# A macaron block on one core: the last sequence in halves, repeated waits dropped, identity products in the opening

**Profiler page.** How to read it: one execution, slowest core, us unless ns; L and a number is a source line. 1 busy time by engine, 2 the same in 40 slices (tenths; PEclk the granted TensorE clock), 3 DMA queues, 4 the chain that set the end, 5 groups by cost and what they waited for, 6 DMA issues and landing times.

```text
span 246.6 us, 6711 instructions
## 1 busy us (share of the span) xinstructions
PE 228.7 (93%) x2454; PEld 169.6 (69%) x2454; DVE 203.6 (83%) x509; ACT 158.2 (64%) x306; POOL 135.1 (55%) x239
## 2 busy tenths in 40 slices
PE   0796899999999999999999999999999999999891
PEld 0475677576766776786686687678679697779670
DVE  3589779987899698779979877688987897888895
ACT  3333546789997896848879768856884866323330
POOL 4722766727555755726784764473454954562424
PEclk9999599999999999999999999999999999999997
DMA  6800010732651251250170143100063000001002
GB/s 203 306 0 1 4 42 21 201 104 64 164 139 43 74 141 45 75 143 4 47 197 18 45 126 89 45 0 3 18 160 107 3 0 3 19 5 44 1 24 64
DMA packets 18864, 17.20 MB, mean 70 GB/s; under 512 B 1808, under 2 KB 18320, under 8 KB 18832
## 3 DMA queue, kind: packets, MB, share of 16 engines
q1 hardware_dynamic: 18112, 15.15, 22.4%
q10 hardware_dynamic: 720, 1.63, 1.8%
HBM read 3.14 MB, written 1.05 MB: 17 GB/s over the span
## 4 chain that ended last, share of the span: by engine, by line
PE 77%; DVE 13%; DMA 4%; issue 3%; ACT 1%; SPq 0%; DVEq 0%; POOL 0%; POOLq 0%
PE G L367 18%; PE G L403 12%; PE G L333 10%; PE G L300 6%; PE Dn L381 6%; PE S L350 5%; PE G L282 5%; PE G L324 4%; DMA x_in<-in_x_dram 4%; PE G L289 3%; PE S L344 3%; PE G L391 2%; DVE hm L1090 1%; DVE z_stats L1042 1%; DVE xm L1062 1%
## 5 line engine op out<-in xcount | busy, mean ns | idle before, releaser
L732 POOL TENSOR_TENSOR A<-A 128x512 f32<-128x512 f32 x32 | 43.6, 1363 | 62.9 <-DVE A L1141 46.0
L367 PE MATMUL G<-A,V 128*32 128x256 f32 (+1 forms) x1024 | 48.1, 327 | 0.0
L1141 DVE SCALAR_TENSOR_TENSOR A<-A,causal 128x1024 f32<-128x1024 f32 x32 | 39.8, 1243 | 7.7 <-ACT A L872 7.6
L367 PEld LDWEIGHTS G<-A,V 128*32 128x32 f32 x1024 | 30.6, 110 | 16.5 <-issue 3.1
L333 PE MATMUL G<-wvT,xaT 128*128 128x512 f32 x64 | 33.0, 596 | 0.5 <-DVE rest L1148 0.3
L872 ACT ACTIVATE A<-S 128x1024 f32<-128x1024 f32 x32 | 32.9, 1028 | 0.0
L403 PEld LDWEIGHTS G<-woT,yT 128*128 128x128 f32 x256 | 29.6, 192 | 2.0 <-issue 1.9
L403 PE MATMUL G<-woT,yT 128*128 128x128 f32 x256 | 30.0, 275 | 0.0
L819 ACT ACTIVATE V<-G 128x512 f32<-128x512 f32 x32 | 18.6, 596 | 10.3 <-PE G L333 10.1
L300 PEld LDWEIGHTS G<-second,hT 99*128 99x128 f32 x192 | 23.2, 191 | 2.0 <-issue 1.4
L300 PE MATMUL G<-second,hT 99*128 99x128 f32 x192 | 24.4, 276 | 0.1
(11 more groups left out here) (89 smaller groups left out, 425.6 us busy)
## 6 DMA issues: line engine op xcount, KB each, us to landing
qs<-parts SPq DMA_DIRECT2D x48, 128.0 KB, 2.4
ks<-parts SPq DMA_DIRECT2D x48, 128.0 KB, 2.4
out_dram<-x_in SPq DMA_DIRECT2D x8, 128.0 KB, 1.8
x_in<-in_x_dram SPq DMA_DIRECT2D x1, 640.0 KB, 9.1
second<-in_second_dram ACTq DMA_DIRECT2D x1, 589.5 KB, 6.4
woT<-in_wo_dram SPq DMA_DIRECT2D x1, 512.0 KB, 9.8
wvT<-in_wv_dram ACTq DMA_DIRECT2D x1, 512.0 KB, 8.3
x_in<-in_x_dram SPq DMA_DIRECT2D x1, 256.0 KB, 3.9
```

Source lines behind the costliest of these rows:

```text
L367: mm = pe.matmul(g_[HALF * j:HALF * (j + 1), L * e + P * key:L * (e + 1)], V[n % NX][:, key, col:col + HALF], a[:, 1:3, j, :] if key == 0 ...
L732: pool.tensor_tensor(a[:, 3, :, :], a[:, 2, :, :], a[:, 0, :, :], ALU.add).then_inc(sum_ready, 1)
L1141: dve.scalar_tensor_tensor(v, v, 1.0, wide, ALU.add, ALU.mult).then_inc(masked, 1)
```

**Old kernel.**

| | before |
|---|---|
| time, median of 3 runs | 248.39 us (247.13 to 248.97) |
| profiled execution, its own time | 248.28 us |
| its span in the profile | 246.6 us |
| TensorE matmul busy | 228.7 us (93%) |
| VectorE busy | 203.6 us (83%) |
| ScalarE busy | 158.2 us (64%) |
| GpSimd busy | 135.1 us (55%) |
| chain that ended last | TensorE 77%, VectorE 13%, DMA 4%, issue 3% |

**Task.**

```python
x = x + 0.5 * ffn(layernorm(x))
x = x + attn(layernorm(x))           # 16 heads, second-order Taylor features, causal
x = x + 0.5 * ffn(layernorm(x))

# ffn: 9 paths of width 32, one chosen for each row
x_mixed = mix[0] * x[s - 1] + mix[1] * x[s] + mix[2] * x[s + 1]
h = einsum('bsd,pdm->bspm', x_mixed, W1) + b1
paths = einsum('bspm,pmd->bspd', h, W2) + b2
idx = argmax(tanh(x_mixed @ Wo1 + bo1) @ Wo2 + bo2)
return layernorm(x + paths[idx]) * gamma + beta
```

**Modification.** The last sequence's path output, residual add, statistics, inverse standard deviation, centring, scaling and store are done for each of its two tiles by itself. Waits on `emptied` semaphores that the same engine has already passed are not emitted again, and a few others that repeat an earlier one are taken out by hand. `keep_busy(count)` multiplies the identity by itself `count` times into a part of PSUM that `scores` writes over later; 30 such products stand at seven places of TensorE's `front`. The orders of the tasks are otherwise as before.

```diff
+        def await_emptied(eng, b, n):
+            if seen_emptied.get((eng, b), 0) < n:
+                seen_emptied[eng, b] = n
+                eng.wait_ge(emptied[b], n)
         def fill(pe, name, *which):
-            if fills[b]:
-                pe.wait_ge(emptied[b], fills[b])
+            await_emptied(pe, b, fills[b])
...
+            def path_out_half(n, f, j):
+                g_, done = fill(pe, "w2", f, n, j)
+                await_drained(pe, "ht", f, n, j)
+                for c in range(3):
+                    mm = pe.matmul(g_[:, 0:D], hT[f][n % 2][0:KCH, j, P * c:P * (c + 1)], w2[0:KCH, c, :],
+                                   start=(c == 0), stop=(c == 2))
+                mm.then_inc(done, 1)
+
+            def keep_busy(count):
+                for _ in range(count):
+                    pe.matmul(S[:, 0, 0:P], ident[:, :], ident[:, :], start=True, stop=True)
...
             def front():
+                keep_busy(13)
                 transpose_in(0, IN)
+                keep_busy(4)
                 path_biases()
                 gate_hidden(0, IN)
+                keep_busy(1)
                 gate_scores(0, IN)
                 path_hidden(0, IN, 0)
+                keep_busy(2)
                 transpose_in(1, IN)
                 path_hidden(0, IN, 1)
                 transpose_in(2, IN)
+                keep_busy(2)
                 transpose_hidden(0, IN, 0)
...
                 path_out(1, IN)
+                keep_busy(5)
                 transpose_in(3, IN)
                 transpose_hidden(2, IN, 0)
                 path_hidden(2, IN, 1)
+                keep_busy(3)
                 gate_hidden(3, IN)
...
-                path_out(7, OUT)
+                path_out_half(7, OUT, 0)
+                path_out_half(7, OUT, 1)
...
-                store(7)
+                store_half(7, 0)
+                store_half(7, 1)
...
-                output_scaling(7, OUT)
+                output_scaling_half(7, OUT, 0)
+                output_scaling_half(7, OUT, 1)
...
-                add_paths(7, OUT)
+                add_paths_half(7, OUT, 0)
                 scale_out(6, OUT)
-                centre_out(7, OUT)
-                scale_out(7, OUT)
+                centre_out_half(7, OUT, 0)
+                add_paths_half(7, OUT, 1)
+                scale_out_half(7, OUT, 0)
+                centre_out_half(7, OUT, 1)
+                scale_out_half(7, OUT, 1)
```

More of the change, by code:

```diff
@@ L158, in macaron @@
         x_new_ready = [sem(f"{layer}_x_new_ready") for layer in ("first", "last")]
+        half_moments_ready = sem("half_moments_ready")
+        half_rstd_ready = sem("half_rstd_ready")
+        half_ready = sem("half_ready")
         a_moments_ready = sem("a_moments_ready")
@@ L193, in macaron @@
         fills = [0] * NRING
+        seen_emptied = {}
+        def await_emptied(eng, b, n):
+            if seen_emptied.get((eng, b), 0) < n:
+                seen_emptied[eng, b] = n
+                eng.wait_ge(emptied[b], n)
         def fill(pe, name, *which):
             b = sum(fills) % NRING
-            if fills[b]:
-                pe.wait_ge(emptied[b], fills[b])
+            await_emptied(pe, b, fills[b])
             fills[b] += 1
@@ L210, in await_drained @@
             b, n = fill_at[(name,) + which]
-            eng.wait_ge(emptied[b], n)
+            await_emptied(eng, b, n)
         def await_filled(eng, name, *which):
@@ L355, in values @@
                 m = NG * n + g
-                for i in range(4):
-                    if g == 0:
-                        await_drained(pe, "v", n, i)
+                if g == 0:
+                    await_drained(pe, "v", n, 3)
                 pe.wait_ge(masked, m + 1)
@@ L385, in spread_den @@
             def spread_den(n, i):
-                if n == 0:
+                if n == 0 and i == 0:
                     pe.wait_ge(const_ready, 1)
-                pe.wait_ge(rden_parts_ready, n + 1)
+                if i == 0:
+                    pe.wait_ge(rden_parts_ready, n + 1)
                 g_, done = fill(pe, "b", n, i)
@@ L590, in restack @@
                 sp.wait_ge(part_ready[i][part], n + 1)
-                if n >= 2:
-                    sp.wait_ge(s_filled[0], NG * (n - 1))
+                if n >= 2 and part == 0:
                     sp.wait_ge(s_filled[1], NG * (n - 1))
@@ L602, in store, with store_half @@
                 sp.dma_start(out_d[n].rearrange("(n p) d -> p n d", p=P), x_out[:, n, :, :]).then_inc(stored, 16)
+            def store_half(n, j):
+                sp.wait_ge(half_ready, j + 1)
+                sp.dma_start(out_d[n, P * j:P * (j + 1), :], x_out[:, n, j, :]).then_inc(stored, 16)
             def front():
@@ L637, in _ @@
             tail()
-            sp.wait_ge(stored, 16 * NSEQ)
+            sp.wait_ge(stored, 16 * (NSEQ + 1))
         @block.gpsimd
@@ L685, in output_scaling, with output_scaling_half @@
                 inverse_std(z_moments[f][i], z_rstd[f][i]).then_inc(z_rstd_ready[f], 1)
+            def output_scaling_half(n, f, j):
+                pool.wait_ge(half_moments_ready, j + 1)
+                r, m = z_rstd[f][n % 2][:, j:j + 1], z_moments[f][n % 2][:, j, 1:2]
+                if j == 0:
+                    pool.wait_ge(x_new_ready[f], n - 1)
+                link.then(pool.tensor_scalar(r, m, EPS_LN, 1.0, ALU.add, ALU.mult))
+                pool.tensor_tensor(r, r, minus_half[:, 0:1], ALU.pow).then_inc(half_rstd_ready, 1)
             def halves():
@@ L1104, in add_paths, with add_paths_half, centre_out_half, scale_out_half @@
                            z_moments_ready[f])
+            def add_paths_half(n, f, j):
+                g_, done = take(dve, "w2", f, n, j)
+                z_ = z[f][n % 2]
+                if j == 0:
+                    dve.wait_ge(x_new_ready[f], n - 1)
+                dve.tensor_tensor(z_[:, j, :], g_[:, 0:D], xn[f][n % NX][:, j, :], ALU.add).then_inc(done, 1)
+                await_drained(dve, "w2", f, n, j)
+                link.then(dve.bn_stats(z_stats[f][n % 2][:, j, :], z_[:, j, :]))
+                dve.bn_aggr(z_moments[f][n % 2][:, j, :], z_stats[f][n % 2][:, j, :]).then_inc(half_moments_ready, 1)
+            def centre_out_half(n, f, j):
+                dve.wait_ge(half_moments_ready, j + 1)
+                i = n % 2
+                link.mark(dve.scalar_tensor_tensor(zn[f][i][:, j, :], z[f][i][:, j, :], z_moments[f][i][:, j, 0:1],
+                                                   gamma_half, ALU.subtract, ALU.mult))
+            def scale_out_half(n, f, j):
+                link.wait()
+                dve.wait_ge(half_rstd_ready, j + 1)
+                dve.wait_ge(xb_ready[f], n + 1)
+                i = n % 2
+                dve.scalar_tensor_tensor(x_out[:, n, j, :], zn[f][i][:, j, :], z_rstd[f][i][:, j:j + 1],
+                                         xb[f][i][:, j, :], ALU.mult, ALU.add).then_inc(half_ready, 1)
             def centre_out(n, f):
```

**Predicted.** The prediction took TensorE to bound the steady part and VectorE to set the time at the end. It summed 248.39 - 1.9 (clock) + 0.4 (end) = 246.9 us, with a range of 245.2 to 249.0.

**Outcome.** The kernel now needs 0.77% less time.

| | before | after |
|---|---|---|
| time, median of 16 runs each | 248.55 us (246.73 to 250.26) | 246.58 us (246.06 to 246.96) |
| ratio | | 0.9923, 95% interval 0.990 to 0.9945 |
| profiled execution: its own time, its span | 248.28 us, 246.6 us | 246.54 us, 244.8 us |
| TensorE matmul busy | 228.7 us | 232.9 us |
| chain that ended last | TensorE 77%, VectorE 13% | TensorE 81%, VectorE 8% |

What follows compares the result with a forecast made beforehand.

Steps and rivals of the forecast that it cites:

- TensorE's clock in the opening: Opening, 26 to 32 us: products in and behind the 22 to 24 us idle stretch keep the clock up, gaining 1.9 us.
- The size of that step: Opening, 26 to 32 us: 5.76 us busy become 3.84 by a ratio of 0.67, a gain of 1.9 us.
- this gain would pass through: Behind the opening: nearly all of the 1.9 us is gained, since TensorE is the bound there.
- the products ahead of the first transposes: Start of the kernel: they gain nothing much, as VectorE waits for the load of x until 10.87 us anyway.
- The loss at the end: Last sequence in halves: last scaling 0.4 to 0.7 us later, last store about 0.2 us shorter, 0.4 us lost.
- dropping the repeated waits: Steady part: waits met long before cost nothing where TensorE is always busy, so leaving them out counts 0.
- the smaller store: End of the kernel: the smaller last store was estimated about 0.2 us shorter.

**Why the prediction was right, and where its sum was not.**

The time was forecast at 246.9 us, 1.5 under the time before, with the most likely outcome within 1%; it came out at 246.58 us and a ratio of 0.9923.

The main cause was named: TensorE's clock in the opening. Before, TensorE was busy for 0.09 us from 22 to 24 us and then worked at a granted clock of 0.50 from 26 to 32 us. With the eight identity products in and just behind that gap alone, the clock stays at 1.00 and the kernel takes 246.45 us; with the 22 earlier products alone the clock falls and it takes 248.93 us; with none it takes 247.91. The Trainium skill says of this, in "TensorE: Matmul & The Clock Gate", section "What's actually happening", that "the default state is throttled, and activity releases the throttle"; the trace agrees, since eight products of no use are all that the changed kernel, at 1.00 over 26 to 32 us, has beyond the one with the earlier products alone, at 0.52. The same section of the Trainium skill gives the two levels as 1.2 and 2.4 GHz; the trace agrees, as the same four matmuls took 1.67 us of the chain at 0.50 and 0.86 at 1.00.

The size of that step was 1.9 us, from a ratio of 0.67 between four matmuls at the two clocks, applied to 5.76 us of busy time. It measured 2.32 us in the profile. The pair at full clock that gave the ratio took 0.70 us; a like pair takes 0.58 at 34.32 us of the changed kernel. With 1.16 us for four instead of 1.40 the ratio is 0.55, and the 5.76 us would have become 3.2, a gain of 2.6 by the same estimate.

That this gain would pass through was right in the main, since TensorE is busy for 40.00 of 40 us from 80 to 120 us: of 2.58 us of lead at 30 us, 2.32 are left at the path output of sequence 6. The loss comes at 48 us, where TensorE waits for a DMA in the profiled execution.

That the products ahead of the first transposes would gain nothing much was right: without any of the 22 early products the time is the same (246.45 us against 246.58, in another session).

The loss at the end was put at 0.4 us. It is 0.5 in the profile (5.8 against 5.3 us from the last sequence's first add), and by its cause: the first half's work comes ahead of the second half's moments, and GpSimd's chain is laid bare, with VectorE idle for 0.52 us ahead of the last scaling. From that scaling's end the span is 0.3 us shorter, not 0.2. With the last sequence whole and the rest of the change kept, the kernel took 246.10 us, against 246.58.

One term failed: dropping the repeated waits was counted as 0, because a wait that was met long before costs nothing where TensorE has no idle time. With the waits put back, the changed kernel takes 246.86 us instead of 246.58, and with the last sequence whole it takes 246.61 with them and 246.10 without, though not all of these ran side by side. The effect lies ahead of the steady part. In both profiled kernels with the late products and all waits, a 128x2 VectorE operation at 34.5 us begins 0.02 or 0.06 us behind the start of a GpSimd copy of 0.62 us and takes 0.61 or 0.58 us instead of 0.17, and TensorE is 0.4 us later from 38 us on. In the three profiled kernels with the late products and without the waits it begins at most 0.03 us ahead of the copy, or with it, and takes 0.17. The Trainium skill, "SBUF — State Buffer", section "Who interferes with whom", says that a VectorE operation in a two-port mode, which `tensor_scalar` can enter if its operands allow it, shares a pair of ports with GpSimd: whoever issues first gets it for the whole instruction, and the other blocks. The trace agrees in the durations, with 0.58 us ending 0.02 us behind the copy in one order and 0.17 in the other; the mode of the operation it doesn't show. That dropping the waits is what shifts VectorE by these hundredths of a microsecond wasn't tried apart. Apart from this meeting they show no gain: without the late products, the kernel with halves and dropped waits is 0.7 us slower than the kernel before in runs of like clock, and the halves account for 0.5 of it. And in the profiled execution of the changed kernel the 0.4 us is lost again to the DMA at 48 us: it is 0.45 us ahead of the kernel with the waits put back at 47 us, and 0.07 ahead at 63.5.

So the sum came near partly by luck: the clock gave 0.4 us more than was forecast and the end cost 0.1 more, the waits gave something where nothing was counted, and a DMA took it back.

What the prediction did not see at all is that the time before is itself a mixture. Runs of the kernel before with a mean granted clock of at most 0.981 had a median of 248.47 us, those at 0.985 to 0.989 had 247.06. Against the first group the change gains 1.9 us, against the second 0.5, and it makes the kernel steadier: its 16 runs lie within 0.9 us, those of the kernel before beside them within 3.5. It isn't proof against the drop: of the 60 runs of the five kernels that hold the eight late products, three had a mean clock of 0.979 to 0.984 and took 249.04 to 249.29 us, where the other 57 had 0.991 or more.

**What to carry to other kernels.**

A half-clock stretch of TensorE behind a short idle gap may be bought off with a few matmuls of no use put into that gap, if TensorE bounds what follows: here eight of them gave 2.32 us in the profile, and 22 at other places gave nothing that the times show. Look at the spread of the runs and their mean clocks before trusting one profile's drop, and compare runs of like clock. A split of the last tile, made to start its store earlier, needs room on the engine that works on it: here VectorE's extra work put the last scaling's end 0.8 us later, counted from the first add, and the smaller store saved 0.3.

**What was not expected of the hardware.**

The length of the clock's drop varies between executions of the same program, by the two groups of mean clocks of the kernel before (0.978 to 0.981 and 0.985 to 0.989). In the profile of the kernel without products the granted clock is 0.50 from 28 to 30 us and 0.68 from 30 to 32, in the one with the early products it is 0.52 over 26 to 32 us, with almost the same orders.

The clock column reads 1.00 in the first 14 us of both profiles, but the transposes say otherwise. Before (one line's instructions: duration in ns, shortest, median, longest; first and last start):

```profile
L259 PE MATMUL G<-ident,xn x6: 421/421/445, 6.3 to 13.6; 128*128 128x128 f32 x6
```

and after, behind 13 products:

```profile
L269 PE MATMUL G<-ident,xn x6: 273/273/302, 6.7 to 12.4; 128*128 128x128 f32 x6
```

The six transposes took 421 ns before and 273 after. A pair of them took 0.63 us at 12.04 us before, and a pair of the same form 0.64 at 27.56 us, where the column reads 0.50, and 0.38 at full clock; so TensorE was slow in the opening too. It cost next to nothing: VectorE waited until 10.87 us for a load of x, and the kernel without the early products is as fast. In this opening the durations tell the clock better than the column.

A 128x2 VectorE operation of 0.17 us took 0.58 us when a GpSimd copy of 0.62 us began 0.06 us ahead of it, and 0.61 at 0.02 us; it took 0.17 where it began 0.01 us ahead of the copy.
